# A recurrence with attention in its shadow: order of the VectorE queue, a clip moved to GpSimd, a later weight split

### Which function is being tuned?

```python
def derivative(q, p, drive):
    dq = q - q ** 3 / 3.0 - p + drive + jnp.tanh(q) @ coupling.T + bias
    dp = EPSILON * (q + ALPHA - BETA * p)
    return dq, dp
# 64 steps, one after the other; each is one RK4 step of four derivatives
# (stages), then q and p are clipped to +-20; drive is x[:, t, :]
q_trace = scan(rk4_step, (cond, cond), x)        # (128, 64, 512)
x = x + q_trace
xn = rms_norm(x, g_norm) * (1 + scale) + shift   # scale, shift = cond @ W_emb + b_emb
q, k, v = split(xn @ W_qkv)                      # 16 heads of 32; q and k are normalized per head
o = softmax(q @ k.T * d ** -0.5) @ v
return x + o + o @ W_out
```

### Which lines change?

`gather` waits for the coupling product in an instruction of its own, for each half, and its additions carry the wait for `known`; before, an instruction of its own waited for `known`, once for both halves, and the additions carried the wait for the product. On VectorE several fillers change places: `sum_heads` moves from behind `find_known` of stage 0 to the start of stage 1, a slot later; `add_x1` moves from stage 0 (or 1) to the start of stage 2 (or the end of stage 3); the additions to `base` and `p_sum` are put so that most stages have two of them between `gather` and `tanh_change`. The clip of p moves from VectorE (end of stage 3) to GpSimd (behind the background of stage 3). The split of `w_qkv` begins at slot 9 in place of 5, its low half at 11 in place of 7.

```diff
--- before.py
+++ after.py
@@ -193,7 +193,7 @@
         pd_part = sb("pd_part", [P, STAGES, CB])
         own = sb("own", [P, CB])
         q1_sq = sb("q1_sq", [P, CB])
-        p_floor = sb("p_floor", [P, CB])
+        p_raw = sb("p_raw", [P, CB])
         base0 = sb("base0", [P, CB])
         p_first = sb("p_first", [P, CB])
         known = [sb(f"known{k}", [P, CB]) for k in range(2)]
@@ -356,7 +356,7 @@
         QK_COPY_AT, V_COPY_AT = [21, 22, 30, 31], [42, 43]
         QK_ADD_AT, V_ADD_AT = [22, 23, 33, 34], [46, 47]
 
-        HEAD_SQ_AT, HEAD_SUM_AT, HEAD_ROOT_AT, HEAD_NORM_AT = [23, 25, 34, 38], [24, 28, 36, 40], [26, 30, 38, 42], [28, 32, 40, 44]
+        HEAD_SQ_AT, HEAD_SUM_AT, HEAD_ROOT_AT, HEAD_NORM_AT = [23, 25, 34, 38], [25, 29, 37, 41], [26, 30, 38, 42], [28, 32, 40, 44]
         QT_AT, KT_AT, QT_COPY_AT, KT_COPY_AT = [31, 32, 33, 34], [44, 45, 46, 47], [35, 39], [49, 51]
         DRIVE_AT, LASTS = [26, 27, 27, 29], KT_COPY_AT[1] + 1
 
@@ -368,9 +368,9 @@
         QKV_PIECES = [(c, j) for j in range(3 * N // PIECE) for c in range(C)]
         OUT_PIECES = [(c, j) for j in range(N // PIECE) for c in range(C)]
         PART_PIECES = C * N // PIECE
-        WQKV_AT, WOUT_AT = 5, [65, 77, 81, 83, 93, 97, 109, 113]
+        WQKV_AT, WOUT_AT = 9, [65, 77, 81, 83, 93, 97, 109, 113]
         GAINS_AT, DIAG_ZERO_AT = [54, 55], [[177, 181, 185, 189], [209, 213, 217, 221]]
-        WQKV_LO_AT = [7 + k for k in range(len(QKV_PIECES))]
+        WQKV_LO_AT = [11 + k for k in range(len(QKV_PIECES))]
         WOUT_LO_AT = [80, 84, 85, 88, 112, 116, 117, 120]
 
         block = ctx.enter_context(nc.Block())
@@ -917,10 +917,10 @@
             def sum_heads(tile, j):
 
                 heads = slice(j * HEADS // 2, (j + 1) * HEADS // 2)
-                dve.wait_ge(qk_sq_ready, 4 * tile + j + 1)
                 if tile:
                     dve.wait_ge(head_eps_ready, 4 * (tile - 1) + j + 1)
-                dve.tensor_reduce(head_sum[:, heads], qk_sq[:, j % 2, :].rearrange("p (h d) -> p h d", d=D), AX.X, ALU.add).then_inc(qk_sum_ready, 1)
+                dve.tensor_reduce(head_sum[:, heads], qk_sq[:, j % 2, :].rearrange("p (h d) -> p h d", d=D), AX.X,
+                                  ALU.add)._wait_ge(qk_sq_ready, 4 * tile + j + 1).then_inc(qk_sum_ready, 1)
 
             def background(slot):
 
@@ -1025,10 +1025,9 @@
             def gather(n, h):
 
                 half = slice(h * HALF, (h + 1) * HALF)
-                if h == 0:
-                    dve.wait_ge(known_ready, n + 1)
+                dve.wait_ge(coupled, 2 * n + h + 1)
                 dve.tensor_tensor(stage_out[n % STAGES][:, half], ps_couple[h], known[n % 2][:, half],
-                                  ALU.add)._wait_ge(coupled, 2 * n + h + 1).then_inc(input_ready, 1)
+                                  ALU.add)._wait_ge(known_ready, n + 1).then_inc(input_ready, 1)
 
             def clip_q(t):
 
@@ -1055,7 +1054,7 @@
                     add_to(p_sum[:, :], q1[:, :], QTOP[0], p_first[:, :])._wait_ge(p_sum_first, t + 1).then_inc(p_sum_step, 1)
                 else:
                     dve.wait_ge(input_ready, 2 * (STAGES * t + s) + 2)
-                    add_to(p_sum[:, :], stage_out[s - 1][:, :], QTOP[s],
+                    add_to(p_sum[:, :] if s < STAGES - 1 else p_raw[:, :], stage_out[s - 1][:, :], QTOP[s],
                            p_sum[:, :])._wait_ge(p_sum_step, STAGES * t + s).then_inc(p_sum_step, 1)
 
             def tanh_change(n, h):
@@ -1083,11 +1082,6 @@
                 dve.tensor_tensor(known[n % 2][:, :], base[:, n % STAGES, :], own[:, :],
                                   ALU.subtract)._wait_ge(own_ready, n + 1).then_inc(known_ready, 1)
 
-            def clip_p(t):
-
-                stt(p_state[:, :], p_sum[:, :], p_limit[:, 0:1], p_floor[:, :], ALU.min,
-                    ALU.max)._wait_ge(p_sum_step, STAGES * (t + 1)).then_inc(p_ready, 1)
-
             def stage0(t):
 
                 n = STAGES * t
@@ -1098,7 +1092,6 @@
                     dve.tensor_copy(tanh_first[:, :, :].rearrange("p c b -> p (c b)"), tanh_of(0)[:, :]).then_inc(tanh_first_ready, 1)
                     dve.wait_ge(scalars_ready, 2)
                     dve.tensor_copy(q_floor, q_limit[:, 1:2].to_broadcast([P, CB])).then_inc(floor_ready, 1)
-                    dve.tensor_copy(p_floor[:, :], p_limit[:, 1:2].to_broadcast([P, CB])).then_inc(floor_ready, 1)
                 background(n)
                 tanh_change(n, 0)
                 tanh_change(n, 1)
@@ -1111,51 +1104,71 @@
                 add_to_p(t, 0)
                 dve.wait_ge(base_ready, n + 1)
                 dve.tensor_tensor(known[n % 2][:, :], base0[:, :], own0[:, :], ALU.subtract)._wait_ge(own_ready, n + 1).then_inc(known_ready, 1)
+
+            def stage1(t):
+
+                n = STAGES * t + 1
                 for tile, j in heads_at(n):
                     sum_heads(tile, j)
-                if t and not heads_at(n):
-                    add_x1(t - 1)
-
-            def stage1(t):
-
-                n = STAGES * t + 1
-                add_to(base[:, 1, :], q1[:, :], GAIN[1][0], pd_part[:, 1, :])._wait_ge(pd_ready, STAGES * t + 2).then_inc(base_ready, 1)
+                if not heads_at(n):
+                    add_to(base[:, 1, :], q1[:, :], GAIN[1][0], pd_part[:, 1, :])._wait_ge(pd_ready, STAGES * t + 2).then_inc(base_ready, 1)
+                    add_to_p(t, 1)
                 background(n)
                 tanh_change(n, 0)
                 tanh_change(n, 1)
                 find_own(n)
-                add_to_p(t, 1)
+                if heads_at(n):
+                    add_to(base[:, 1, :], q1[:, :], GAIN[1][0], pd_part[:, 1, :])._wait_ge(pd_ready, STAGES * t + 2).then_inc(base_ready, 1)
+                else:
+                    start_base2(t)
                 find_known(n)
+                if heads_at(n):
+                    start_base2(t)
+                else:
+                    end_base2(t)
+
+            def start_base2(t):
+
                 add_to(base[:, 2, :], q1[:, :], GAIN[2][0], pd_part[:, 2, :])._wait_ge(pd_ready, STAGES * t + 3).then_inc(base2_step, 1)
-                if t and heads_at(n - 1):
+
+            def end_base2(t):
+
+                dve.wait_ge(input_ready, 2 * (STAGES * t + 1) + 2)
+                add_to(base[:, 2, :], stage_out[0][:, :], GAIN[2][1], base[:, 2, :])._wait_ge(base2_step, t + 1).then_inc(base_ready, 1)
+
+            def stage2(t):
+
+                n = STAGES * t + 2
+                heads = heads_at(n - 1)
+                if heads:
+                    end_base2(t)
+                add_to(base[:, 3, :], q1[:, :], GAIN[3][0], pd_part[:, 3, :])._wait_ge(pd_ready, STAGES * t + 4).then_inc(base3_step, 1)
+                if t and not heads:
                     add_x1(t - 1)
-
-            def stage2(t):
-
-                n = STAGES * t + 2
-                dve.wait_ge(input_ready, 2 * n)
-                add_to(base[:, 2, :], stage_out[0][:, :], GAIN[2][1], base[:, 2, :])._wait_ge(base2_step, t + 1).then_inc(base_ready, 1)
                 background(n)
                 tanh_change(n, 0)
                 tanh_change(n, 1)
                 find_own(n)
-                add_to(base[:, 3, :], q1[:, :], GAIN[3][0], pd_part[:, 3, :])._wait_ge(pd_ready, STAGES * t + 4).then_inc(base3_step, 1)
+                add_to(base[:, 3, :], stage_out[0][:, :], GAIN[3][1], base[:, 3, :])._wait_ge(base3_step, 2 * t + 1).then_inc(base3_step, 1)
                 find_known(n)
-                add_to(base[:, 3, :], stage_out[0][:, :], GAIN[3][1], base[:, 3, :])._wait_ge(base3_step, 2 * t + 1).then_inc(base3_step, 1)
-                add_to_p(t, 2)
+                add_to_p(t, 1 if heads else 2)
 
             def stage3(t):
 
                 n = STAGES * t + 3
+                heads = heads_at(n - 2)
                 dve.wait_ge(input_ready, 2 * n)
                 add_to(base[:, 3, :], stage_out[1][:, :], GAIN[3][2], base[:, 3, :])._wait_ge(base3_step, 2 * t + 2).then_inc(base_ready, 1)
+                add_to_p(t, 2 if heads else 3)
                 background(n)
                 tanh_change(n, 0)
                 tanh_change(n, 1)
                 find_own(n)
-                add_to_p(t, 3)
+                if heads:
+                    add_to_p(t, 3)
                 find_known(n)
-                clip_p(t)
+                if heads and t:
+                    add_x1(t - 1)
 
             def find_scale():
 
@@ -1305,6 +1318,11 @@
                 pool.wait_ge(p_ready, t + 1)
                 pool.tensor_tensor(pd_part[:, 0, :], drive_of(t), p_state[:, :], ALU.subtract).then_inc(pd_ready, 1)
                 pool.tensor_scalar(p_first[:, :], p_state[:, :], PTOP, None, ALU.mult).then_inc(p_sum_first, 1)
+
+            def clip_p(t):
+
+                pool.wait_ge(p_sum_step, STAGES * (t + 1))
+                pool.tensor_scalar(p_state[:, :], p_raw[:, :], p_limit[:, 0:1], p_limit[:, 1:2], ALU.min, ALU.max).then_inc(p_ready, 1)
 
```

(1 more changed line is left out.)

### What did one profiled run look like?

One profiled execution on the slowest core, in us unless ns is written; L12 is line 12 of the kernel. 1 busy time (PEld: TensorE's weight loads), 2 busy tenths in 40 slices (PEclk: granted clock), 3 DMA queues, 4 the chain that ended last, 5 costly groups with the idle time before them and its releaser, 6 DMA issues.

```text
span 500.9 us, 21599 instructions; the slowest of 8 cores (495.3 to 500.9 us)
## 1 busy us (share of the span) xinstructions
PE 451.2 (90%) x6496; PEld 340.2 (68%) x6496; DVE 422.5 (84%) x2602; ACT 270.4 (54%) x1239; POOL 298.4 (60%) x635
## 2 busy tenths in 40 slices
PE   0679999999999999999999999999999968699995
PEld 0568788766776777677767766776677646367774
DVE  2869999999999999999999999999899933699961
ACT  1446755556666656655565565556555432365651
POOL 2448854467867776776567577757784664023433
PEclk9999999999999999999999999999999988799999
DMA  7960000000020001001100100020002002514351
GB/s 186 334 242 3 3 4 3 23 5 2 4 66 3 3 9 60 3 5 44 25 3 3 49 21 3 4 65 3 3 3 67 3 0 65 168 65 149 111 164 64
DMA packets 10403, 25.54 MB, mean 51 GB/s; under 512 B 1712, under 2 KB 1712, under 8 KB 9904
## 3 DMA queue, kind: packets, MB, share of 16 engines
q1 hardware_dynamic: 9712, 23.60, 15.5%
q10 hardware_dynamic: 576, 0.56, 0.5%
HBM read 15.77 MB, written 8.39 MB: 48 GB/s over the span
## 4 chain that ended last, share of the span: by engine, by line
DVE 39%; PE 31%; issue 11%; ACT 10%; DMA 5%; POOL 2%; DVEq 1%; SPq 1%; POOLq 0%; ACTq 0%
DVE stage_out L1030 10%; DVE psum L1049 9%; PE psum L537 9%; DVE tanh_delta L1072 9%; PE psum L525 8%; ACT tanh_f L799 6%; DMA wqkv_f<-w_qkv 5%; PE psum L643 4%; DVE known L1083 3%; PE psum L600 3%; ACT tanh_step L799 2%; PE psum L452 2%; POOL head_rms L1330 2%; DVE psum L1109 1%; PE psum L620 1%
## 5 line engine op out<-in xcount | busy, mean ns | idle before, releaser
L537 PE MATMUL psum<-tanh_delta,coup_hi 128*128 128x16 f16 x4096 | 151.7, 175 | 13.8 <-DVE tanh_delta L1072 5.4
L537 PEld LDWEIGHTS psum<-tanh_delta,coup_hi 128*128 128x128 f16 x4096 | 129.3, 105 | 26.0 <-DVE tanh_delta L1072 20.5
L799 ACT ACTIVATE tanh_f<-stage_out 128x32 f32<-128x32 f32 x384 | 67.7, 223 | 121.7 <-DVE stage_out L1030 121.4
L537 PEld LDWEIGHTS psum<-tanh_moved,coup_lo 128*128 128x128 f16 x1000 | 58.8, 122 | 78.6 <-issue 69.9
L1072 DVE TENSOR_TENSOR tanh_delta<-tanh_f,psum 128x32 f16<-128x32 f32 x384 | 59.2, 188 | 25.8 <-ACT tanh_f L799 4.7
L1049 DVE SCALAR_TENSOR_TENSOR psum<-stage_out,psum 128x64 f32<-128x64 f32 x384 | 79.0, 221 | 0.4 <-issue 0.4
L1306 POOL TENSOR_TENSOR pd_part<-drive,p_state 128x64 f32<-128x64 f32 x64 | 20.9, 327 | 94.0 <-DVE p_state L1088 93.8
L525 PE MATMUL psum<-wqkv_lo,xg_hi 128*128 128x512 f32 (+1 forms) x114 | 76.0, 697 | 0.0
L537 PE MATMUL psum<-tanh_moved,coup_lo 128*128 128x16 f16 x1000 | 74.2, 185 | 1.6 <-POOL tanh_moved L1314 0.4
L525 PE MATMUL psum<-wqkv_hi,xg_lo 128*128 128x512 f32 (+1 forms) x125 | 74.4, 644 | 0.0
L1030 DVE TENSOR_TENSOR stage_out<-psum,known 128x32 f32<-128x32 f32 x512 | 72.9, 183 | 1.2 <-issue 0.7
(11 more groups left out here) (147 smaller groups left out, 873.8 us busy)
## 6 DMA issues: line engine op xcount, KB each, us to landing
v_scratch<-v_row SPq DMA_DIRECT2D x16, 256.0 KB
x_all<-v_scratch SPq DMA_DIRECT2D x8, 512.0 KB, 4.3
wqkv_f<-w_qkv SPq DMA_DIRECT2D x1, 3072.0 KB, 25.0
x_all<-x_T SPq DMA_DIRECT2D x4, 512.0 KB, 24.5
wemb_f<-w_emb SPq DMA_DIRECT2D x1, 2048.0 KB, 16.0
x_scratch<-x_row SPq DMA_DIRECT2D x8, 256.0 KB
x_in<-x_scratch SPq DMA_DIRECT2D x8, 256.0 KB, 4.5
out<-wemb_f SPq DMA_DIRECT2D x8, 256.0 KB, 4.3
```

The lines of the kernel that those rows point to most:

```text
L537: mm = pe.matmul(ps_chunk(chunk), w[:, k, chunk * P:(chunk + 1) * P], x[:, k, :], start=(anew and k == 0 and chunk % 2 == 0), stop=(k == C ...
L799: act.activation(tanh_of(n)[:, half], stage_in(n)[:, half], ACT.Tanh, scale=to_q[s]).then_inc(tanh_f32_ready, 1)
```

### What were the times without the change?

| what | value |
|---|---|
| time, median of 3 runs | 501.99 us (501.18 to 502.41) |
| profiled execution: time / span of its slowest core | 502.72 us / 500.9 us |
| spans of the 8 cores | 495.3 to 500.9 us |
| busy share of the span: PE / DVE / ACT / POOL | 90% / 84% / 54% / 60% |
| chain that ended last: DVE / PE / issue / ACT / DMA | 39% / 31% / 11% / 10% / 5% |
| first and last `gather` on the slowest core | 18.7 us and 401.2 us |

### What was predicted before the run?

The prediction took VectorE (39% of the chain that ended last) and TensorE (31%) to set the recurrence's end in turn. Its terms, 4.2 + 3.6 + 5 - 5, gave about 8 us: 494 us expected, range 485 to 501 us.

### What happened to the run time?

About level: a run takes 0.47% less time than it did.

| | before | after |
|---|---|---|
| time, median of 5 runs (lowest to highest), us | 501.99 (501.18 to 502.57) | 499.45 (499.27 to 500.03) |
| profiled execution, spans of the cores, us | 495.3 to 500.9 | 494.4 to 497.8 |
| first to last gather, core with the longest span / median core, us | 382.4 / 379.7 | 377.8 / 377.8 |
| stages 5 to 9, median core, us | 9.20 | 7.14 |
| stages 10 to 255, median core, us | 364.7 | 364.6 |

The ratio is 0.9953, 95% interval 0.9938 to 0.9967: faster by 2.5 us, where 8 were forecast. The last two lines of the table, worked out from the starts of the gathers in the two traces, say where: what the loop gained lies in the five stages around the wait for w_qkv, and the 246 stages behind them, which hold nearly all that was done to VectorE's order, take the same time.

What follows compares the result with a forecast made beforehand.

Steps and rivals of the forecast that it cites:

- ScalarE stands still for 4.18 us at the split: At slot 5 ScalarE waits for w_qkv; four more slots can run before the wait, so all of it goes: 4.2 us.
- Moving the head sum: Between known and gather of stage 0: gather 0.23 us earlier in 28 stages, about 0.1 us returned in each; 3.6 us net.
- add_x1, a filler and the clip: Moving add_x1, a second filler of stage 2 and the clip of p frees 0.05 us in some 100 stages: 5 us.
- The clip on GpSimd should just be in time: The clip of p, moved to GpSimd, should end just in time for the next base; no size of its own.
- The separate wait for the product: At gather, a wait of its own loses up to 0.06 us a stage in an estimated 80 stages: 5 us.
- The slower outcome: Product already last nearly everywhere: separate wait costs 15 us over nearly 256 stages, moved fillers return nothing; 513 us; slower 0.10.

### Why was the prediction right in direction and wrong in size?

The kernel became faster by 2.5 us, not by 8. The whole gain is the later split of w_qkv: made alone in the kernel before, it took 499.16 us, the full change 499.45. The rest of the change, the order of VectorE's queue, the form of the waits and the clip on GpSimd, sums to nothing: the 246 stages behind the wait for w_qkv took 364.7 us before and 364.6 after. The stretches from tanh_change to the next gather did become 14.4 us shorter over these stages, and the gaps from gather to tanh_change became 14.1 us longer. Of either figure 9.5 us are only gather's first half starting earlier while its second half waits for TensorE's product; counted from the second half, 5.0 us were won and 4.7 given back.

What took those 5.0 us back is GpSimd's lateness for the most part, as a run shows. VectorE takes its queue in order, and the change put additions that need GpSimd's parts of base ahead of tanh_change while those parts come later than before. With five row operations of GpSimd's background cut to an eighth from tile 2 on, the changed kernel's loop, from the first to the last gather, was 3.0 us shorter (374.9 against 377.8), while the same cut in the kernel before with the later split changed nothing (378.1 against 378.2). The gaps, counted from the second half, fell by 3.2 of the 4.7 us.

Point by point:

- *ScalarE stands still for 4.18 us at the split, so 4.2 us go.* Right in kind, too large: it was worth 2.65 us (501.81 to 499.16). The 4.18 us were those of one core in one execution; the eight cores of that execution stood still for 1.7 to 4.2 us, with a median of 2.6. Even on that core the five stages around the wait became only 3.7 us shorter (10.83 to 7.16), for ScalarE also stands still for some 0.6 us in the stages beside.
- *Moving the head sum gives 0.23 us in 28 stages and loses about 0.1 in the gap, 3.6 us net.* Near in size, for another reason. Stage 0 and stage 1 of such a step together took 3.15 us before and 2.99 to 3.10 after, 0.45 us a tile or 3.1 us in seven. The gap took the sum without loss (0.56 us), but known of stage 1 now waited for base[1], put right ahead of it: 0.32 us behind it where 0.13 is usual. With base[1] back in the gap the loop was 1.6 us shorter.
- *add_x1, a filler and the clip free 0.05 us in some 100 stages, 5 us.* This is the step that failed. It counted what left the stretch and not what the same additions wait for in the gap. Instead of 5 us won, these moves lost some 4.3: that is an estimate by difference, since the stages behind the split gained 0.1 us in all, the head sums 3.1 and the waits 1.3. It agrees with the steps: two of each tile, those in which GpSimd has a head norm and further row operations, went from 5.70 to 6.05 and from 5.71 to 6.01 us, 4.5 us in seven tiles, and it is these two that the lighter GpSimd made shorter again.
- *The clip on GpSimd should just be in time.* It was not, in steps behind a head sum: the first part of base began 0.48 us behind the gather (255.16 to 255.64 in the trace of the change), 0.13 before (251.37 to 251.50), and known of the next stage 0 came 0.1 to 0.17 us later. With the clip alone back on VectorE that lateness went, but the clip then stood ahead of the gather: 498.90 us, a draw. The Trainium skill, Perfetto Trace Analysis, "Optimizing Scalar/DVE Operations", says that offloading between GpSimd and VectorE "might not help", and gives as reason a port that both share. This trace agrees with the outcome, with 498.90 against 499.45 us; the reason seen here is GpSimd's queue, since the lighter GpSimd left the kernel before with the later split as it was.
- *The separate wait for the product loses 5 us.* Wrong in sign. With the old waits put back the loop was 1.3 us longer (time 500.13 us). The loss that it priced is there, and in more stages than its 80: by the semaphore events of the traces gather's second half starts 0.09 us behind its product where an instruction of its own waits for it, 0.02 where the addition carries the wait, and in the changed kernel the product came last there in 148 of 246 stages (in 4 before). But the prediction forgot the wait that went, which wins as much where known comes last: gather followed the start of known by 0.32 us behind an instruction that waits for it, by 0.24 where the addition carries the wait.
- *The slower outcome, 513 us, with the product last nearly everywhere.* It didn't come. The two halves of gather tell which came last: 0.28 us for both where both products were there, 0.35 where the second was awaited. In the middle of the loop (stages 65 to 223) that was so in no stage before and in more than half of the stages after. So VectorE's new order, with the new form of the waits, did make the product last in most stages.

That the direction came out right rests on the split alone: the other three terms, forecast at 3.6, 5 and -5 us, came out near 3.1, -4.3 and 1.3. Left open are some 1.5 us of the 4.7 in the gaps, which the lighter GpSimd did not return; it was lighter in five of the seven tiles only, and two of the wide gaps partly stayed.

### What carries over to other kernels?

In an engine that takes its queue in order, a filler is free only if both hold: the slot has room, and its inputs are there when the slot begins. Before moving work ahead of a critical operation, read when each input lands against the new place, and where it is made on another engine, what stands ahead of it there. And a stall read on the slowest core of one execution is an upper bound; look at the same row on all cores before it goes into a sum. Of two waits of one operation, let the operation carry the one that ends last: here that was worth 0.07 us (0.02 against 0.09 behind the event).

### What did the runs show of the hardware?

- Operations of VectorE on 128x64 f32 that don't need each other start 0.13 us apart though each lasts 0.22; one that needs the result of the operation right ahead of it started 0.24 us behind where it carries the wait, 0.32 behind a wait of its own. Of operations chained with and without semaphores, the Trainium skill, VectorE: DVE Perf Modes, "The DRAIN you can't avoid", says that "the semaphore costs nothing extra". This trace differs for operations as small as these: waiting for the operation right ahead cost 0.11 to 0.19 us (0.24 or 0.32 in place of 0.13), and putting another operation between in 28 stages shortened the loop by 1.6 us.
- An instruction of its own that waits cost 0.07 us more here than the same wait carried by the operation. By the semaphore events gather started 0.09 us behind the last of its inputs in the first form and 0.02 in the second, for known (kernel before, kernel after) and for the product (kernel after, old waits put back) alike.
- TensorE's granted clock made no difference to the loop: in the kernel after, core 1 had a mean of 0.667 (0.50, the lower level, 1.2 GHz, from 87 to 402 us, after TensorE had been busy for 24.7 of the 25 us up to 85) and took 377.80 us from first to last gather; core 2, with a mean of 0.986, took 377.62.
